# Score operands spread over all partitions, and a new order for clears, maxima rows and modulations

**Trace summary.** How to read it: one execution, slowest core, us unless ns; L and a number is a source line. 1 busy time by engine, 2 the same in 40 slices (tenths; PEclk the granted TensorE clock), 3 DMA queues, 4 the chain that set the end, 5 groups by cost and what they waited for, 6 DMA issues and landing times.

```text
span 314.6 us, 5527 instructions
## 1 busy us (share of the span) xinstructions
PE 234.9 (75%) x1709; PEld 191.9 (61%) x1709; DVE 193.3 (61%) x565; ACT 114.7 (36%) x283; POOL 68.9 (22%) x88
## 2 busy tenths in 40 slices
PE   5979108559799489976988685498697999999800
PEld 2643105249587377855676473488696899999700
DVE  3484400764657367867676453687776877776346
ACT  1212000113235323534355253345554456565400
POOL 2030100101011101110510320017240244444563
PEclk9599756955779879979899797599689999999965
DMA  6999898199626990079322122214136233340083
GB/s 217 286 240 334 163 122 104 47 156 169 223 87 200 141 163 0 23 106 117 127 79 88 27 92 60 74 57 119 60 98 160 57 103 120 110 132 32 2 274 126
DMA packets 31227, 38.51 MB, mean 122 GB/s; under 512 B 4169, under 2 KB 26058, under 8 KB 31200
## 3 DMA queue, kind: packets, MB, share of 16 engines
q1 hardware_dynamic: 25488, 30.07, 45.9%
q10 hardware_dynamic: 3840, 3.86, 3.9%
q0 software_dynamic: 1872, 4.23, 3.9%
HBM read 16.60 MB, written 14.86 MB: 100 GB/s over the span
## 4 chain that ended last, share of the span: by engine, by line
PE 46%; DVE 18%; SPq 15%; DMA 8%; issue 6%; ACT 4%; POOL 1%; ACTq 0%; DVEq 0%; POOLq 0%
PE ST L1053 10%; SPq L376 5%; PE Y L1053 4%; SPq L403 4%; PE A L1053 4%; SPq L436 4%; PE Y L1110 3%; PE SQ L1096 3%; DMA wstage<-in_wproj 3%; PE ST L1075 2%; PE TB L1053 2%; DVE rowmax L857 2%; PE ST L1022 2%; PE SQ L1235 2%; PE BB L1053 2%
## 5 line engine op out<-in xcount | busy, mean ns | idle before, releaser
L857 DVE TENSOR_REDUCE rowmax<-SQ 128x2 f32<-128x256 f32 (+1 forms) x64 | 34.7, 552 | 37.5 <-PE SQ L1096 37.2
L594 ACT ACTIVATE PR<-ST 128x384 f32<-128x384 f32 x64 | 31.0, 490 | 40.5 <-PE ST L1075 39.9
L1092 PE MATMUL SQ<-mask_b,ident_b 128*128 128x256 bf16 x64 | 21.0, 329 | 24.6 <-DMA arena_lo<-qk_lo 20.6
L1096 PE MATMUL SQ<-arena_lo,arena_hi 65*128 65x256 f32 (+1 forms) x128 | 33.7, 354 | 0.0
L1075 PE MATMUL ST<-arena_hi,arena_lo 67*128 67x256 f32 (+1 forms) x128 | 30.2, 321 | 0.0
L554 POOL DMA_INDIRECT ys<-V,target x23 | 22.4, 974 | 26.6 <-DVE target L1005 22.6
L529 POOL TENSOR_TENSOR ra<-ra,rb 128x256 f32<-128x256 f32 x8 | 7.8, 969 | 85.1 <-DVE rb L902 85.1
L1096 PEld LDWEIGHTS SQ<-arena_lo,arena_hi 65*128 65x128 f32 x128 | 24.8, 240 | 0.1
L517 POOL DMA_INDIRECT xs<-rows,slot x16 | 16.6, 1036 | 37.9 <-DVE slot L824 34.1
L1075 PEld LDWEIGHTS ST<-arena_hi,arena_lo 67*128 67x128 f32 x128 | 22.5, 220 | 1.4
L1092 PEld LDWEIGHTS SQ<-mask_b,ident_b 128*128 128x128 bf16 x64 | 7.0, 110 | 26.4 <-DMA arena_lo<-qk_lo 21.1
(11 more groups left out here) (234 smaller groups left out, 662.3 us busy)
## 6 DMA issues: line engine op xcount, KB each, us to landing
wstage<-in_w SPq DMA_DIRECT2D x14, 352.0 KB
xs<-gb_bc SPq DMA_DIRECT2D x9, 520.0 KB, 8.6
xs<-gb_bc ACTq DMA_DIRECT2D x7, 520.0 KB, 4.2
PR<-xs SPq DMA_DIRECT2D x19, 130.0 KB, 2.1
arena_hi<-qk_hi SPq DMA_DIRECT2D x16, 128.0 KB, 5.2
arena_lo<-qk_hi SPq DMA_DIRECT2D x16, 128.0 KB, 6.2
spread<-mods SPq DMA_DIRECT2D x4, 384.0 KB
wstage<-in_wmod SPq DMA_DIRECT2D x1, 1024.0 KB, 6.6
```

What stands on the lines that cost most here:

```text
L594: nc.scalar.activation(PR[:, n % PSLOTS, :], ST[n % 2][:, 0:3 * P], ACT.Exp, scale=D ** -0.5)\
L857: VE.tensor_reduce(rowmax[:, t, col:col + 2], src, AX.X, ALU.max).then_inc(S["sq_free"], 1)
L1092: M(bk[:, :, t * P:(t + 1) * P], ident_b[:, :], mask_b[:, :].unsqueeze(1).to_broadcast([P, 2, P]), start=True, stop=False, skip_group_chec ...
L1096: last = M(bk[:, e, 0:(t + 1) * P], unit(0, b, c)[0:Q_ROWS, at + t * P:at + (t + 1) * P], unit(1, b, c)[0:Q_ROWS, at:at + (t + 1) * P], st ...
```

**Timings so far.**

- time, median of 3 runs (lowest to highest): 316.73 us (313.58 to 317.7)
- the profiled execution: own time, span: 316.44 us, 314.6 us
- busy PE, PEld, DVE, ACT, POOL: 75%, 61%, 61%, 36%, 22%
- mean granted TensorE clock: 0.844
- chain that ended last: PE 46%, DVE 18%, SyncE's queue 15%, DMA 8%

**Reference program.**

```python
mod = (silu(c) @ wmod).reshape(4, 6, 1, 256)
sa, ca, ga, sb, cb, gb = (mod[:, i] for i in range(6))
ga = (2 * (ga >= 0) - 1) * maximum(abs(ga), 0.25)      # gb likewise
h = layernorm(x) * (1 + ca) + sa
q, k, v = rope(split(h @ w_atten.T))                   # v without rope
att = softmax(causal(q @ k.T / 4))
x = x + ga * ((att @ v) @ w_proj.T)
h = layernorm(x) * (1 + cb) + sb
x = x + gb * (top2_experts(h) + shared_expert(h))
```

**Modification.** The operand rows of a stack go to every eighth partition (offsets 0, 4 and 1) instead of 48 adjoining ones, the maxima rows to partitions 126 and 127, and products run over 126 or 128 rows. The rows between are set to 0 (queries) and -1 (keys) once, by POOL, VectorE and ScalarE, whole units at a time, in place of the transfers of `fixed_rows`. Three clears instead of nine stay ahead of the first stack; fourteen go on ScalarE's queue in steps -12 to 14. The second batch's stacks are placed behind the first batch's first maxima rows. The later modulations move from VectorE to POOL, and POOL's rotary addition for the second batch to VectorE. The split of the gate and projection weights (`settle`) goes from step -13 to step 0, and the early weight parts from steps -5, 3, 11, ... to 4, 10, 16, ...

```diff
-STACK = 3 * D
-Q_ROWS = P // 2 + 1
-K_ROWS = Q_ROWS + 2
+SPREAD = P // D
+STACK_AT = (0, SPREAD // 2, 1)
+Q_ROWS = P - 2
...
 FRONT_AT = {"stats": -30, "norm": -29, "h_turn": -26, "qkv0": -25, "qk_turn0": -22, "qkv1": -22, "qk_turn1": -19,
-            "stack0": -20, "stack1": -15}
+            "stack0": -18, "stack1": -15}
 FRONT_FIRST = {"stats": -28, "norm": -28, "h_turn": -26, "qkv0": -24, "qk_turn0": -23, "qkv1": -22, "qk_turn1": -20,
-               "stack0": -20, "stack1": -19}
-FRONT_SECOND = {"stats": -39, "norm": -36, "h_turn": -35, "qkv0": -31, "qk_turn0": -28, "qkv1": -27, "qk_turn1": -26,
-                "stack0": -25, "stack1": -20}
+               "stack0": -20, "stack1": -20}
+FRONT_SECOND = {"stats": -39, "norm": -36, "h_turn": -35, "qkv0": -32, "qk_turn0": -28, "qkv1": -28, "qk_turn1": -25,
+                "stack0": -20, "stack1": -17}
-MAXIMA_AT = {"m_turn0": -5, "m_turn1": 5}
+MAXIMA_AT = {"m_turn0": -5, "m_turn1": 4}
...
-SETTLE = FRONT_FIRST["stack1"] + 6
+SETTLE = 0
...
-EARLY_CLEAR = 9
-CLEAR_AT = range(0, 2 * (PADS - EARLY_CLEAR), 2)
+EARLY_CLEAR = 3
+CLEAR_AT = range(-12, 2 * (PADS - EARLY_CLEAR) - 12, 2)
...
-    return -5 + 8 * n if n < EARLY_W else STEPS * B + 1 + 2 * (n - EARLY_W)
+    return 4 + 6 * n if n < EARLY_W else STEPS * B + 1 + 2 * (n - EARLY_W)
...
         def _(sp):
-            def fixed_rows(parity):
...
             sp.wait_ge(S["pad_ready"], 3)
-            fixed_rows(0)
             for n in range(EARLY_CLEAR):
                 clear(sp, n)
-            fixed_rows(1)
...
             def stack(b, c):
                 sp.wait_ge(S["t_free"], T_TURN["front", "qk_turn1", b] + 1)
+                if b < 2:
+                    sp.wait_ge(fixed_sem[b], 4)
...
-                        sp.dma_start(unit(which, b, c)[D * s:D * (s + 1), :].bitcast(F32),
+                        sp.dma_start(unit(which, b, c)[STACK_AT[s]:P:SPREAD, :].bitcast(F32),
                                      qk_p[part][:, j * T:(j + 1) * T].bitcast(F32)).then_inc(stack_sem[b % 2][c], 16)
...
         def _(pool):
+            G.memset(unit(1, 0, 0).bitcast(F32), -1.0).then_inc(S["fixed_even"], 1)
+            G.memset(unit(0, 0, 1).bitcast(F32), 0.0).then_inc(S["fixed_even"], 1)
...
+            def later_modulations():       # as on VectorE before, on G; |g| by two maxima and a sum
...
+                    if (stage, name, b) == ("front", "stack1", 0):
+                        later_modulations()
-                    if name in ("qkv0", "qkv1"):
+                    if name in ("qkv0", "qkv1") and b != 1:
                         i = TILES * b + int(name[-1])
                         pool.wait_ge(S["a_free"], A_TURN[stage, name, b] + 1)
                         G.tensor_tensor(ra[:, 0:C], ra[:, 0:C], rb[:, 0:C], ALU.add).then_inc(S["rope_added"], 1)
...
         def _(act):
-            act.wait_ge(S["pad_ready"], 2)
+            def fixed(which, parity, c):
+                source = negone if which else padrow[:, 0:T]
+                nc.scalar.copy(unit(which, parity, c).rearrange("p (j t) -> p j t", t=T),
+                               source.unsqueeze(1).to_broadcast([P, PAIRS, T])).then_inc(fixed_sem[parity], 1)
+
+            act.wait_ge(S["pad_ready"], 3)
             act.wait_ge(S["ld_c"], 16)
             nc.scalar.activation(csig[:, :, :], cT[:, :, :], ACT.Exp, scale=-1.0).then_inc(S["c_exp"], 1)
+            fixed(1, 0, 1)
...
                         nc.scalar.copy(h_p[0][:, :], hf).then_inc(S["h_hi"], 1)
+                        if b == 1:
+                            fixed(0, 1, 1)
+                            fixed(1, 1, 1)
...
+                        if b == 0:             # behind the copy of V in qkv0 and qkv1
+                            fixed(t, 1, 0)
...
             VE.memset(zero8[:, :], 0.0)
+            VE.memset(unit(0, 0, 0).bitcast(F32), 0.0).then_inc(S["fixed_even"], 1)
...
                         dve.wait_ge(S["a_free"], A_TURN[key] + 1)
+                        if b == 1:
+                            VE.tensor_tensor(ra[:, 0:C], ra[:, 0:C], rb[:, 0:C], ALU.add).then_inc(S["rope_added"], 1)
                         VE.tensor_tensor(ra[:, C:], ra[:, C:], rb[:, C:], ALU.add).then_inc(S["rope_added"], 1)
...
-                    last = M(ST[n % 2][:, j * T:(j + 1) * T - j * P], unit(1, b, c)[0:K_ROWS, at:at + P],
-                             unit(0, b, c)[0:K_ROWS, at:(pair + 1) * T], start=False, stop=(j == 1), skip_group_check=True)
+                    last = M(ST[n % 2][:, j * T:(j + 1) * T - j * P], unit(1, b, c)[:, at:at + P],
+                             unit(0, b, c)[:, at:(pair + 1) * T], start=False, stop=(j == 1), skip_group_check=True)
```

More of the change, by code:

```diff
@@ L226, in program @@
         delta = sb("delta", [P, C])
-        negone = delta[0:D, 0:T]
+        negone = delta[:, 0:T]
         rows = sb("rows", [P, NTILES, ROW])
@@ L468, in _ @@
                     sp.wait_ge(S["xs_clear"], 16 * PADS)
-                    for parity in range(2):
-                        sp.wait_ge(fixed_sem[parity], 64)
                     sp.dma_start(gb_bc[:, :, :], mods[:, 3 * C:4 * C].unsqueeze(0).to_broadcast([P, B, C]))\
@@ L514, in inverse_root @@
                 G.tensor_tensor(rstd[:, ln, :], veps[:, ln, :], neghalf[:, :], ALU.pow).then_inc(ready, 1)
+            def later_modulations():
+                pool.wait_ge(S["mod_copied"], 2)
+                G.tensor_scalar(mod4[:, C:2 * C], mod4[:, C:2 * C], 1.0, None, ALU.add).then_inc(S["mod_ready"], 1)
+                g, size, sign = mod4[:, 2 * C:4 * C], ysb[0:B, 0:2, :], ysb[0:B, 2:4, :]
+                g = g.rearrange("p (j n) -> p j n", j=2)
+                G.tensor_scalar(size, g, 0.0, None, ALU.max)
+                link(G.tensor_scalar(sign, g, -1.0, 0.0, ALU.mult, ALU.max))
+                link(G.tensor_tensor(size, size, sign, ALU.add))
+                link(G.tensor_scalar(size, size, FLOOR, None, ALU.max))
+                link(G.tensor_scalar(sign, g, 0.0, 2.0, ALU.is_ge, ALU.mult))
+                link(G.tensor_scalar(sign, sign, 1.0, None, ALU.subtract))
+                G.tensor_tensor(g, sign, size, ALU.mult).then_inc(S["mod_ready"], 1)
             def scatter(i, r):
@@ L759, in constants @@
                 VE.tensor_copy(ident_b[:, :], ident_f[:, :]).then_inc(S["consts_ready"], 1)
[L761 to L772, removed]
             def later_weights():
@@ L911, in _ @@
                         low(lo, TB[:, :].rearrange("p (j q) -> p j q", j=4), hi).then_inc(S["t_free"], 1)
-                    if (stage, name, b) == ("front", "stack1", 0):
-                        later_modulations()
                     if name == "settle":
@@ L941, in _ @@
                             for parity in range(2):
-                                dve.wait_ge(fixed_sem[parity], 64)
+                                dve.wait_ge(fixed_sem[parity], 4)
                         VE.tensor_tensor(delta[:, :], A[:, 0:C], spread[:, 2, :], ALU.mult).then_inc(S["a_free"], 1)
@@ L1065, in scores_keys @@
                     pe.wait_ge(S["m_odd" if c else "m_even"], 32 * (b + 1))
-                if pair == 0 and b < 2:
-                    pe.wait_ge(fixed_sem[b], 64)
                 keep_warm(WARM_STEP, ST[n % 2], P, WARM_BLOCKS)
@@ L1086, in scores_queries @@
                     pe.wait_ge(S["consts_ready"], 1)
-                if k % 8 == 0 and b < 2:
-                    pe.wait_ge(fixed_sem[b], 64)
                 if n >= 2:
```

**Effect.** Faster: a run takes 5.7% less time than it did.

The changed kernel takes 298.06 us (median of 4 runs, 296.66 to 299.3); the kernel before took 316.43 us beside it. The ratio is 0.943, 95% interval 0.9345 to 0.9515. The profiled execution of the changed kernel has a span of 295.1 us, 19.5 us less than before.

A forecast was written before the change was run, and what follows sets the result against it. The prediction took the transfer-issuing queue to bound the start, TensorE and VectorE the attention loop. Gains of 11.5, about 4 and 5 us, summed as 20 to 21, less 1 us given back, led to 297 us, range 286 to 309.

The forecast's parts named there:

- The queue ahead of the first stack: At the start: without nine clears and four fixed-row transfers ahead, the stack issues near 25.3 us, not 36.83; 11.5 us gained.
- The landing of the first half and the wider spread: First batch's first half: six transfers and a 7 us landing where 11.6 went by; about 4 us gained, partly by spread.
- The weights' split at step 0: Moving the split after the first maxima removes an 8.61 us wait for the weights' load; counted as 5 us gained.
- The giving back: Fourteen clears on ScalarE's queue, some just ahead of the first maxima rows, load the DMA engines while stacks land; 1 us lost.
- The collision ahead of the third batch: Clears colliding with landing stacks cost 6.61 us on the chain before the third batch; it stays, the spread may shorten it.
- The strongest way to no gain: In the loop, ScalarE's clears block it; stack, maxima rows and weight parts queue behind them, giving back 17 us: 314 us.
- The modulations at POOL's pace: Before the attention loop: the modulations, at POOL's pace, still end before step 0.

The follow-up runs named there:

- e2: The changed kernel with nine clears ahead of the first stack again, fixed rows still made by engines: 298.67 us, ratio 0.9534.
- e5: The kernel before with spread rows and engine-made fixed rows alone, all tables and places as before: 289.70 us, ratio 0.9179.
- e8: The kernel before with spread rows, engine-made fixed rows, and the weights' split and early weight parts in the change's late places: 293.37 us, ratio 0.9275.
- e1: The changed kernel with only the spread undone, a stack's parts on 48 adjoining partitions again: 313.06 us, ratio 0.9925.

**Why the time was forecast well, and the reasons were not.**

The prediction said 297 us, and 298.06 was measured, at a ratio of 0.943. That the number came so close is luck in good part, since errors of opposite sign cancelled. Step 0, the first exponential of the attention loop, came 18.4 us earlier, where 20 to 21 were forecast; 1.5 us of that were lost by step 8; and 4.5 us for which the sum had no term came where the third batch begins, between steps 19 and 20.

The main cause of the gain is the way in which the attention operands reach their memory. They are brought by stacks, transfers of 128 KB that put the parts of queries and keys under each other. With only the fixed rows of the operand (those that hold 0 or -1 throughout) made by engines, and no longer by transfers on the queue ahead of the first stack, the kernel before goes from 316.05 to 300.36 us; with the operand rows spread to every eighth partition as well, to 289.70 us. Everything else in the change, the new order, takes 8 us of that back.

1. **The queue ahead of the first stack, put at 11.5 us.** The prediction blamed nine clears and four transfers of fixed rows together. The size of the shift was right: the first stack was issued at 26.07 us instead of 36.83. But the change took away more than it needed: with nine clears put back ahead of the stack the changed kernel took 298.67 us, no loss that can be told, since nine clears that begin at 7.6 us have left the queue by 21.3 us, and the operands are complete only near 25 us. Taking away the fixed rows was enough. There were eight such transfers in the kernel before, not four; they held the queue from 7.86 to 11.36 us and from 27.86 to 36.8 us, 12.2 us in all, about as much as the stack was late. That does not make them the sole cause: whether moving six clears alone would have been enough too was not run, and an estimate from the same timeline says nearly, as six of the nine clears are 10.9 us by their share of 16.41, without which the queue would be free near 25.9 us.

2. **The landing of the first half and the wider spread, put at 4 us.** At the place for which it was made the term was right: from the issue of the first stack to the first product went 11.57 us before and 7.51 after, 4.06 us less; with only the spread undone it was 10.20 us, so some 2.7 of the 4 were the spread's. The main miss is what the prediction put at nothing: the spread in all stacks behind the first half. With only the spread undone, the changed kernel took 313.06 us: 15 us lost, of which 6.9 stood at step 0, 10.7 at step 8 and 14.7 at step 20. On the old order the spread was worth 10.7 us (300.36 to 289.70). A stack transfer lands in a median of 2.4 to 3.2 us on spread rows (the changed kernel, e2, e5, e8) and in 5.2 to 7.1 us on adjoining ones (the kernel before, e1), and with adjoining rows the transfers behind it were late too: a weight part took 9.92 us on the chain instead of 4.30, and ScalarE waited 7.6 us instead of 2.5 us until the first stacks had been read.

   Leaving every other partition free does as much as leaving seven of eight: with every second partition, 32 in reach, transfers land in 2.5 us and the kernel takes 296.91 us. So the two spread forms land alike, in 2.5 and 2.4 us, and adjoining rows in more than twice that, 5.2 to 7.1 us. That adjoining partitions share a way in was the author's theory: the times agree with it, and no run shows what they share.

3. **The weights' split at step 0, put at 5 us.** Up to step 0 most of it came: with the split of the projection weights (into a high and a low part) and the early weight parts put back to their old places, the changed kernel reached step 0 3.7 us later. Yet the kernel as a whole took no longer (296.21 us). The early weight parts had moved along with the split: in the changed kernel the first is asked for at 59.58 us, behind twelve stack transfers, and ScalarE waits 4.41 us for it between two exponentials. The prediction did not price that wait. Nor was the 8.61 us on the chain the price of the place; it was that of the load's late arrival, behind everything else in the queue: with the stacks gone early and the split at its old place, ScalarE waits 2.86 us for the load, before 21.2 us. Alone on the kernel before, the late places gave 318.35 us (ratio 1.0003 to 1.0134), and on the kernel with spread rows 293.37 us instead of 289.70.

4. **The giving back, put at 1 us for the clears.** The new order as a whole costs 8 us (289.70 to 298.06), where the prediction reckoned with the 5 us of the split less this 1. The late split and weight parts explain about 4 of the 8 (289.70 to 293.37). The rest lies in the other moves and stays open.

5. **The collision ahead of the third batch, which "stays, and the spread may shorten it".** It did not stay: a stack transfer stood on the chain there for 6.61 us before, none after. Between steps 19 and 20 the lead grows by 4.5 us; with the spread undone 5.42 us of stack transfer stand on the chain again.

6. **The strongest way to no gain, put at 314 us: clears that block ScalarE.** It was not seen: a pair of clears takes 0.94 to 0.98 us of ScalarE's queue, and moving six of them back to SyncE's queue changed nothing that can be told. The modulations at POOL's pace end at 41.4 us, as forecast well before step 0 (53.40 us).

**What to carry to other kernels.**

Ask of a transfer that stands on the chain where it lands as well as when it is issued: here blocks of 16 rows landed in half the time (2.5 us instead of 5.4 us or more) when every other partition between them was left free, and the products that read them could take rows of zeros between (a median of 335 ns over 67 rows and over 128). Add up a blocked queue by kind of transfer, and ask how much has to go for the rest to have left before its follower is ready. A change of several parts that gains what was forecast still deserves to be taken apart: here one part alone is 8 us faster than the whole.

**What the runs showed of the hardware.**

- More rows cost TensorE nothing in these products: the keys products have a minimum, median and maximum of 218, 335 and 562 ns over 67 rows before, and the same three numbers over 128 rows after. The line of the products, of before and of after (instruction, count, ns min/median/max, first and last start us, forms):

```profile
L1075 PE MATMUL ST<-arena_hi,arena_lo x128: 218/335/562, 71.1 to 187.5; 67*128 67x256 f32 x64, 67*128 67x128 f32 x64
```

```profile
L1080 PE MATMUL ST<-arena_hi,arena_lo x128: 218/335/562, 52.7 to 166.9; 128*128 128x256 f32 x64, 128*128 128x128 f32 x64
```

- How long a transfer holds the issuing queue depended on what went before it: four transfers of fixed rows (576 KB together) took 3.4 us of issue ahead of the clears, and the four like them 8.8 us behind the clears. Nine clears of 520 KB each took 13.36 to 13.72 us at the head of the queue (e8, e5, e2) and 16.41 us behind four transfers of fixed rows. What in the queue makes the difference was not tested.
- TensorE's granted clock was low where TensorE stood idle: before, it was 0.94 over 25 to 36.8 us, 0.50 over 36.8 to 48.4 us, in which TensorE stood still, and 0.72 over 48.4 to 71.8 us, up to step 0; after, 0.98 from 25 us to step 0. The busy time of TensorE falls from 234.9 to 224.4 us with the same 1709 matmuls. So a part of the gain may come through the clock, as TensorE idles less (busy 18.30 us of the 23.4 us from 25 to 48.4 us, where it was busy 7.18 us before); it was not separated.
